# A parallel transformer layer on one core: the first weight chunk decoded in two stages, and tokens turned by DMA instead of TensorE

## What was changed

- Chunk 0 is decoded in two stages: its 512 columns of gate and up first, its 256 columns of down afterwards. Only chunk 0 has its scales spread by a matmul; the scales of the others come by DMA.
- The second batch's tokens are loaded and split earlier in the programs of all engines; in the shared phase the product of gelu and up is formed in slot n and no longer in slot n + 2, and its rounding in slot n + 1.
- From the third batch on, ScalarE and VectorE split the normalized tokens where they lie in SBUF, and a DMA transpose turns both pieces. TensorE transposes only the first two batches. The slots in TOKENS move: from 0-based batch 3 on they were 29, 42, 56, ... and become 40, 54, 67, ...
- The last five steps (LATE = 251) use ScalarE's gelu in one pass, and the very last low piece is formed by VectorE instead of GpSimd.

```diff
+LATE = STEPS * B - 5
 def token_slots():
-    slots = [-1, 0, 15]
-    for b in range(3, B):
-        first = max(STEPS * (b - 2) + 2, slots[-1] + 2)
-        slots.append(min(l + VALUES + 4 for l in LATENT if l + VALUES + 4 >= first))
-    return slots
+    return [-1, 0, 15] + [max(l + VALUES + 2 for l in LATENT if l + VALUES + 2 <= min(STEPS * b - 6, LATENT[b] - 4)) for b in range(3, B)]
+def stage_columns(s):
+    return (0, 0, FIRST_PART) if s == 0 else (0, FIRST_PART, 3 * S) if s == 1 else (s - 1, 0, 3 * S)
...
         # SyncE
+            def transpose_tokens(b):
+                sp.wait_ge(x_split, b + 1)
+                if b > 2:
+                    sp.wait_ge(gu_done, last_step(b - 3) + 1)
+                    sp.wait_ge(q_done, b - 2)
+                sp.dma_start_transpose(xT_both[:, b % 3].rearrange("p a t (c s) -> p (a t c) s", c=TT),
+                                       x_pieces[:, :, :, :, :].rearrange("p a t c d -> p (a t c d)")).then_inc(xT_loaded[b % 2], 16)
...
+                    if b > 1 and n == TOKENS[b] + 2:
+                        transpose_tokens(b)
...
         # ScalarE
             def tokens_hi(b):
-                if b > 2:
-                    act.wait_ge(gu_done, last_step(b - 3) + 1)
-                    act.wait_ge(q_done, b - 2)
+                if b > 1:
+                    if b > 2:
+                        act.wait_ge(xT_loaded[(b - 1) % 2], 16 * ((b - 1) // 2))
+                    act.wait_ge(xn_ready, TT * (b + 1))
+                    hi_piece(x_pieces[:, 0], xn[:, :, :].rearrange("p c (d t) -> p t c d", t=KT), 1.0, x_hi_done)
+                    return
...
-                if 2 * STEPS < n <= STEPS * B:
+                if 2 * STEPS < n <= LATE:
                     tanhs(n - 1)
-                if n < 2 * STEPS:
-                    gelus(n)
-                elif n < STEPS * B:
-                    squares(n)
-                if 2 <= n < 2 * STEPS + 2:
-                    intermediate_hi(n - 2)
+                if n < 2 * STEPS or LATE <= n < STEPS * B:
+                    gelus(n)
+                elif n < LATE:
+                    squares(n)
+                if n == 0:
+                    tokens_hi(1)
+                if 1 <= n <= 2 * STEPS:
+                    intermediate_hi(n - 1)
...
         # VectorE
+            def last_lo(n):
+                dve.wait_ge(i_hi_done, n - 2 * STEPS + 1)
+                nc.vector.tensor_tensor(i_lo[:, n % 4, :], inter[:, n % 3, :], i_hi[:, n % 4, :], ALU.subtract).then_inc(i_last, 1)
...
+                if n < 2 * STEPS:
+                    gated(n)
...
-                if 2 <= n < STEPS * B + 2:
+                if 2 * STEPS + 2 <= n < STEPS * B + 2:
                     gated(n - 2)
...
             shifted(0)
             valued(0)
             scaled(0)
+            stats(1)
             tokens_lo(0)
-            stats(1)
             moments(1)
+            weights_lo(0)
             shifted(1)
-            weights_lo(0)
             valued(1)
             scaled(1)
             shifted(2)
+            valued(2)
+            tokens_lo(1)
+            scaled(2)
+            weights_lo(1)
...
         # TensorE
+            def tokens_ready(b):
+                if b < 2:
+                    pe.wait_ge(x_split, b + 1)
+                else:
+                    pe.wait_ge(xT_loaded[b % 2], 16 * (b // 2))
...
-                    if b > 0 and n == TOKENS[b]:
+                    if b == 1 and n == TOKENS[b]:
                         transpose_tokens(b)
```

More of the change, by code:

```diff
@@ L43 @@
 PROBS = 5
-SPREAD = 3
+FIRST_PART = 512
 EPS = 1e-5
@@ L181, in layer @@
         pT = shared[:, 0:12 * S].bitcast(F16).rearrange("p (h c q) -> p h c q", h=KEPT, q=P)
-        sc_rows, give = sc[0:SPREAD * P // 16, SPREAD - 1, :], spread[0:SPREAD * P // 16, 0:SPREAD * P]
+        sc_rows, give = sc[0:P // 16, 0, :], spread[0:P // 16, 0:P]
         moved = sb("moved", [P, 2, 3 * S], I32)
@@ L204, in layer @@
         aw_loaded, aw_hi_done, aw_ready = [sem(f"aw_loaded{lot}") for lot in range(3)], sem("aw_hi_done"), sem("aw_ready")
-        pk_loaded = [sem(f"pk_loaded{c}") for c in range(CHUNKS)]
+        pk_loaded = [sem(f"pk_loaded{s}") for s in range(CHUNKS + 1)]
         sc_rows_loaded, sc_spread, give_ready = sem("sc_rows_loaded"), sem("sc_spread"), sem("give_ready")
         decode, value_ready = sem("decode"), sem("value_ready")
-        w_float = [sem(f"w_float{c}") for c in range(CHUNKS)]
+        w_float = [sem(f"w_float{s}") for s in range(CHUNKS + 1)]
         w_hi_done, w_ready = sem("w_hi_done"), sem("w_ready")
@@ L341, in _ @@
             load_tokens(0)
-            for c in range(SPREAD):
-                sp.dma_start(sc_rows[P // 16 * c:P // 16 * c + P // 16, :], scales[:, c, :]).then_inc(sc_rows_loaded, 16)
-            load_chunk(0)
+            sp.dma_start(sc_rows, scales[:, 0, :]).then_inc(sc_rows_loaded, 16)
+            load_first(0)
+            load_tokens(1)
+            load_first(1)
             load_chunk(1)
-            load_tokens(1)
             load_chunk(2)
@@ L436, in _ @@
             pool.wait_ge(const_ready, 1)
-            nc.gpsimd.tensor_copy(give[:, :].rearrange("k (j r) -> k j r", r=16),
-                                  ident[0:SPREAD * P // 16, 0:SPREAD * P // 16].rearrange("k (j one) -> k j one", one=1).to_broadcast([SPREAD * P // 16, SPREAD * P // 16, 16])).then_inc(give_ready, 1)
+            nc.gpsimd.tensor_copy(give.rearrange("k (j r) -> k j r", r=16),
+                                  ident[0:P // 16, 0:P // 16].rearrange("k (j one) -> k j one", one=1).to_broadcast([P // 16, P // 16, 16])).then_inc(give_ready, 1)
             for c0 in (0, 2 * P):
@@ L554, in slot @@
                         attention_hi(b)
-                    if b > 0 and n == TOKENS[b] + 1:
+                    if b > 1 and n == TOKENS[b] + 1:
                         tokens_hi(b)
@@ L567, in slot @@
                     exponentials(h)
-                if 2 * STEPS < n <= STEPS * B:
+                if 2 * STEPS < n <= LATE:
                     tanhs(n - 1)
-                if n % 4 == 2 and n // 4 + 2 < CHUNKS:
-                    weights_hi(n // 4 + 2)
-                if n < 2 * STEPS:
-                    gelus(n)
-                elif n < STEPS * B:
-                    squares(n)
-                if 2 <= n < 2 * STEPS + 2:
-                    intermediate_hi(n - 2)
+                if n < 2 * STEPS or LATE <= n < STEPS * B:
[6 more added lines that the diff above has]
+                    intermediate_hi(n - 1)
+                if n == 1:
+                    weights_hi(2)
+                if n % 4 == 0 and 4 <= n < 4 * CHUNKS - 4:
+                    weights_hi(n // 4 + 2)
                 for h in heads[:1]:
@@ L607, in _, with shifted @@
         def _(dve):
[L613 to L616, removed]
+            def shifted(s):
+                c, c0, c1 = stage_columns(s)
+                dve.wait_ge(pk_loaded[s], 16 if c == 0 else 16 * 2)
+                if s > 0:
+                    dve.wait_ge(value_ready, s)
                 for nibble, left in ((0, 28), (1, 24)):
-                    op = nc.vector.tensor_scalar(moved[:, nibble, :], pk[:, c % IN_FLIGHT, :], left, 3,
+                    op = nc.vector.tensor_scalar(moved[:, nibble, c0:c1], pk[:, c % IN_FLIGHT, c0:c1], left, 3,
@@ L629, in scaled, with valued @@
-            def scaled(c):
-                if c > 1:
[L632 to L636, removed]
+            def valued(s):
+                c, c0, c1 = stage_columns(s)
+                if s > 0:
+                    dve.wait_ge(w_float[s - 1], 1)
+                dve.wait_ge(decode, s + 1)
+                upper = moved[:, :, :].bitcast(U16).rearrange("p a (n two) -> p a n two", two=2)[:, :, c0:c1, 1]
+                nc.vector.tensor_scalar(value[:, :, c0:c1], upper, 0x8E00, None, ALU.bitwise_and).then_inc(value_ready, 1)
@@ L637, in scaled @@
+            def scaled(s):
+                c, c0, c1 = stage_columns(s)
+                if c > 1:
+                    dve.wait_ge(w_ready, s - 1)
+                dve.wait_ge(value_ready, s + 1)
+                if c == 0:
+                    dve.wait_ge(sc_spread, s + 1)
+                    row = so[:, c0:c1].rearrange("p (one n) -> p one n", one=1)
                 else:
                     row = sc[:, c % IN_FLIGHT:c % IN_FLIGHT + 1, :]
-                nc.vector.scalar_tensor_tensor(out=wf[:, c % 2], in0=value[:, :, :].bitcast(F16), scalar=VALUE_UP,
-                                               in1=row.to_broadcast([P, 2, 3 * S]),
-                                               op0=ALU.mult, op1=ALU.mult).then_inc(w_float[c], 1)
+                nc.vector.scalar_tensor_tensor(out=wf[:, c % 2, :, c0:c1], in0=value[:, :, c0:c1].bitcast(F16), scalar=VALUE_UP,
+                                               in1=row.to_broadcast([P, 2, c1 - c0]),
+                                               op0=ALU.mult, op1=ALU.mult).then_inc(w_float[s], 1)
```

(39 more changed lines are left out.)

65 lines of the change are left out of this document (31 added, 34 removed).

## The program it belongs to

```python
x = L0_attn_x                       # (16, 256, 256) float32
xn = layernorm(x)
# attention: 16 heads of 16, keys and values from a latent of 64, causal window of 128 plus 16 first tokens
q, latent = xn @ Wq, xn @ Wkv
k, v = latent @ Wk, latent @ Wv
attn = softmax(where(mask, q @ k.T * 16 ** -0.5, min))      # per head
attention = (attn @ v) @ Wo
# feed-forward: weights are packed 4-bit codes with a scale for each block of 32
Wg, Wu, Wd = dequant(gate), dequant(up), dequant(down)      # 2048x256, 2048x256, 256x2048
gate, up = xn @ Wg.T, xn @ Wu.T
inter = gelu_tanh(gate) * up
out = x + attention + inter @ Wd.T
```

## Baseline

| what | before |
|---|---|
| median of 3 runs | 723.23 us |
| profiled execution, its own time / its span | 722.26 / 720.5 us |
| PE (TensorE matmul) busy | 690.7 us, 96% of the span |
| DVE (VectorE) busy | 628.1 us, 87% |
| ACT (ScalarE) busy | 585.4 us, 81% |
| POOL (GpSimd) busy | 479.9 us, 67% |
| PE busy in each 100 us from 100 to 700 us | 97.57, 98.20, 99.08, 97.65, 97.44, 96.85 us |
| share of the DMA engines there | 0.82, 0.78, 0.83, 0.81, 0.74, 0.73 |
| DMA transposes of the probabilities | 128, median 3.7 us from issue to landing |
| DMA transposes of the row sums | 16, median 3.8 us |

### Its profile

The page is one execution under the profiler, slowest core; times in us unless marked ns, Lnnn a source line. Parts: engine busy times, 40 slices in busy tenths (PEclk is TensorE's granted clock), DMA queues, the critical chain, the costliest instruction groups (busy, mean ns, idle before and its releaser), DMA issues.

```text
span 720.5 us, 21658 instructions
## 1 busy us (share of the span) xinstructions
PE 690.7 (96%) x7340; PEld 582.1 (81%) x7340; DVE 628.1 (87%) x2301; ACT 585.4 (81%) x1922; POOL 479.9 (67%) x621
## 2 busy tenths in 40 slices
PE   6889999999999999999999999999999999999997
PEld 3678888878887878788888888888888887878886
DVE  8997389889989898989898988898889989888986
ACT  4545499888889888989898889898898888888962
POOL 4284457676767667677676766767686767666763
PEclk9999999999999999999999999999999999999999
DMA  5611449696968796779788776978786868586660
GB/s 177 178 45 37 127 97 197 143 185 120 215 140 156 173 195 111 184 162 197 143 143 208 169 151 151 186 156 175 162 173 125 210 118 178 125 192 147 107 130 15
DMA packets 264073, 108.16 MB, mean 150 GB/s; under 512 B 220676, under 2 KB 258052, under 8 KB 263964
## 3 DMA queue, kind: packets, MB, share of 16 engines
q1 hardware_dynamic: 263964, 106.80, 69.9%
HBM read 31.27 MB, written 20.97 MB: 73 GB/s over the span
## 4 chain that ended last, share of the span: by engine, by line
PE 62%; DVE 17%; issue 8%; POOL 8%; DMA 2%; ACT 1%; SPq 1%; DVEq 0%; POOLq 0%; ACTq 0%
PE gu L894 29%; PE acc L894 14%; PE so L894 5%; PE m L894 4%; PE so L1027 4%; PE r_ps L894 4%; POOL p_pieces L394 4%; POOL i_lo L387 3%; DVE probs L768 3%; DVE chain L781 3%; DVE i_hi L801 2%; DVE chain L775 2%; DVE inter L794 2%; DMA rT<-r_pieces 2%; PE m L929 1%
## 5 line engine op out<-in xcount | busy, mean ns | idle before, releaser
L387 POOL TENSOR_TENSOR i_lo<-inter,i_hi 128x256 f16<-128x256 f32 x256 | 182.2, 712 | 222.6 <-DVE i_hi L801 181.7
L520 ACT ACTIVATE probs<-probs,nmax 128x128 f32<-128x128 f32 (+1 forms) x512 | 230.1, 450 | 65.1 <-DVE nmax L768 62.4
L894 PE MATMUL gu<-xT_hi,w_hi 128*128 128x256 f16 x1024 | 239.6, 274 | 8.3 <-DVE xT_lo L644 3.3
L894 PE MATMUL gu<-xT_lo,w_hi 128*128 128x256 f16 x1024 | 239.0, 274 | 0.0
L394 POOL TENSOR_TENSOR p_pieces<-probs,p_pieces 128x384 f16<-128x384 f32 x256 | 234.4, 919 | 4.0 <-ACT p_pieces L460 1.9
L768 DVE CUSTOM_DVE_ANT_0 probs<-so,mask 128x128 f32<-128x128 f32 (+1 forms) x512 | 176.9, 352 | 52.4 <-PE so L894 46.7
L894 PE MATMUL gu<-xT_hi,w_lo 128*128 128x256 f16 x1024 | 154.5, 274 | 0.0
L460 ACT ACTIVATE p_pieces<-probs 128x384 f16<-128x384 f32 x256 | 131.3, 513 | 3.6
L894 PE MATMUL acc<-w_hi,i_hi 128*128 128x256 f16 x480 | 130.9, 273 | 1.2 <-POOL i_lo L387 0.9
L894 PE MATMUL acc<-w_hi,i_lo 128*128 128x256 f16 x480 | 130.8, 273 | 0.0
L894 PE MATMUL acc<-w_lo,i_hi 128*128 128x256 f16 x480 | 130.8, 273 | 0.0
(11 more groups left out here) (93 smaller groups left out, 950.6 us busy)
## 6 DMA issues: line engine op xcount, KB each, us to landing
q_rows<-q_pieces SPq DMA_DIRECT2D x16, 512.0 KB, 3.7
k_rows<-k_pieces SPq DMA_DIRECT2D x32, 256.0 KB, 3.0
q_stack<-q_rows SPq DMA_DIRECT2D x16, 512.0 KB, 4.6
k_stack<-k_rows SPq DMA_DIRECT2D x32, 256.0 KB, 4.2
x_in<-x SPq DMA_DIRECT2D x16, 256.0 KB, 3.3
x_res<-x SPq DMA_DIRECT2D x16, 256.0 KB, 4.3
out<-o_sb SPq DMA_DIRECT2D x15, 256.0 KB, 3.0
shared<-packed SPq DMA_DIRECT2D x8, 384.0 KB, 4.5
```

Of the source, the lines that this page charges most:

```text
L387: nc.gpsimd.tensor_tensor(i_lo[:, n % 4, :], inter[:, n % 3, :], i_hi[:, n % 4, :], ALU.subtract).then_inc(i_split, 1)
L520: op = nc.scalar.activation(probs[:, h % PROBS, c0:c1], probs[:, h % PROBS, c0:c1], ACT.Exp, bias=nmax[:, h % 4, t:t + 1], scale=-1.0, acc ...
L894: op = nc.tensor.matmul(out_, w, moving, start=begin and j == 0, stop=end and j == len(terms) - 1, skip_group_check=loose)
```

## On the chip

Run time went up by 0.61%.

The changed kernel takes 727.41 us (median of 6 runs, 727.01 to 728.88) against 723.19 us (722.83 to 724.68): the ratio is 1.0061, with a 95% interval of 1.0051 to 1.0071. It is slower by 4.2 us.

What follows compares the result with a forecast made beforehand. The prediction took TensorE as the bound in the long middle; gains of 4 (start) + 9 (transposes) + 1 (third batch's wait) + 1.5 (end) = 15.5 us, less 1 us, took 723.19 us to 708.5 us, range 703.5 to 715.

Steps and rivals of the forecast that it cites:

- The middle: Between start and end: fourteen batches lose four TensorE transposes each, 0.6 to 0.75 us per batch, 8.4 to 10.5 us, summed as 9.
- 1 us for a fuller VectorE and DMA: Whole kernel: a deduction of 1 us set against the 15.5 us of gains.
- The rival: Fourteen more DMA transposes delay probabilities or come late, stalling TensorE once or twice per batch: 727 us; slower by over 0.2%: 0.07.
- The start: Kernel start: third group of gate products near 18 us, about 5 us earlier; 4 us counted in the sum.
- the third batch's wait of about 1 us: Before 53.69 us: TensorE's wait for the third batch's normalized tokens goes, 1 us won.
- The charge of 1 to 2 us for a full VectorE: Start: VectorE, almost full until 50 us, may keep 1 to 2 us of the 5 us gain.
- The end: Last products, 714.09 to 716.42 us: one-pass gelu and the subtraction on VectorE take 1.5 us off.

## Afterwards

### Why the prediction was wrong

The forecast was 708.5 us with a range of 703.5 to 715; measured were 727.41 us. It added up gains at the start, in the middle and at the end. The middle is the stretch from the first attention head's maximum (the start of VectorE's first instruction for head 0, at 90.25 us before) to the last head's (693.10 us before).

**The middle (forecast: 9 us won by the loss of fourteen transposes, 7.7 us of it in this stretch, which has twelve; measured: 5.3 us lost). This is the step that failed, and the main cause of the outcome.** The forecast took PE as the bound of the middle and counted its transposes as time won. The work did go: the place of each transpose passes 0.48 to 0.58 us sooner, not 0.75 us, about 6.5 us for the twelve in this stretch. But the change also gave the statistics, the normalizing and the split of tokens other slots: nine slots behind a latent instead of eleven, so that they meet the slots in which GpSimd forms the attention's low piece and VectorE splits keys and values, and for batches 8 to 12 only 4 or 5 slots ahead of their use instead of 16. The forecast had no term for the slots, only 1 us for a fuller VectorE and DMA. With ten of the batches put back to the slots of before (29 to 164 instead of 40 to 175), still turned by DMA and with nothing else altered, the kernel took 718.38 us (ratio to the kernel before 0.9929, 0.9907 to 0.9950): 9.0 us less than the changed kernel, and the stretch between the first and last head's maximum fell from 608.12 to 597.94 us. With the tokens back on TensorE that stretch was 601.75 us and the kernel took 723.24 us. So the DMA turn was a good trade, about 4 us here, and its slots cost about 10 us.

How the slots cost is shown in part. TensorE waited for VectorE: of the 10.2 us, 6.4 us are waits for the heads' maxima and 3.3 us waits for products, less 2.5 us won back elsewhere. Five batches whose tokens stood 18 slots ahead of their use cost 2.9 us without any wait for turned tokens, so the work that shares a slot costs by itself. Five with a lead of 4 or 5 slots cost 7.5 us, of which 2.5 us are waits for turned tokens; the other 5 us are not divided between the shared slots and the short lead. VectorE's instructions were stretched: the low piece of the tokens took 1.0 to 1.4 us in seven batches instead of 0.68 us, 14.0 us for all fourteen instead of 10.2 us in the better slots. Rounding a product, 0.29 us for VectorE alone, took up to 1.28 us. In the trace, 24 roundings of the changed kernel last over 0.7 us, each beside a GpSimd instruction, and each ends 0.15 to 0.16 us behind the end of that instruction. The Trainium skill ("SBUF — State Buffer", Who interferes with whom) says that VectorE and GpSimd share a pair of SBUF ports as an exclusive lock, which blocks the later of the two until the first is done, for casts in a two-port mode and, against a GpSimd instruction that reads SBUF, for VectorE instructions with two SBUF inputs; the ends of these roundings agree. But the roundings are not what the slots cost: the kernel before has 21 of over 0.7 us, the kernel with the better slots has 24 as well, and all 224 take 90.1 us in the changed kernel and 89.4 us in that one. The same page's rule bears on the split: before it read one operand from PSUM and always took 0.68 us, now it reads both from SBUF. The share of the loss that is this lock, and not the plain crowding of three engines' queues, was not measured by itself.

**The rival (forecast: 727 us if the DMA transposes delay the probabilities or come late).** The time is nearly that by coincidence; the mechanism is another. (The forecast's 727 us follows from 1.3 us of stalls per batch in all; 1.3 us beyond the gain, as it says, would give about 736 us.) Waits of PE for turned tokens make up 2.5 us of the 10.2 us that the changed slots cost (2.2 us by the profile's own count of idle time). The DMA transposes of the probabilities landed after 4.0 us at the median instead of 3.7 us, and no wait of PE is put down to them. The better slots ran at a higher DMA share (0.90 against 0.85 from 300 to 400 us). Coming late is real where the lead is short: with the tokens turned by DMA in the slots of before for all batches, two or three slots were left for the last three, and they made PE wait 9.0 us.

**The start (forecast: third group of gate products 5 us earlier, 4 us kept; measured: 7.4 us earlier, nothing kept).** The first half was right. So was the reading of the third batch's wait of about 1 us: it went with the transposes, and their place passes 1.86 us sooner. The charge of 1 to 2 us for a full VectorE is the term that was too small: the gain was gone by slot 22, and the first head's maximum came 1.5 us late. VectorE does the same amount of work from 24 to 80 us (46.6 us after, 46.9 before), but starts the last chunk's low weights at 79.8 us instead of 70.4. TensorE's waits between 16 and 92 us rose from 5.5 to 12.5 us: 3.8 us for products, 2.8 us for low weights, 3.0 us for GpSimd's low pieces, and others. The change had also moved the decode of chunks 2 to 7 two to four slots later, and ScalarE's rounding of a chunk from ahead of its slot's gelu to behind it; the forecast had no term for either. In the timeline scaling, ScalarE's rounding and the low weights of a chunk now follow one another within about one slot, and a product of gelu and up waits for the gelu behind that rounding. Which of these matters most is not settled. With the products alone two slots later again, the kernel took 731.34 us; with the decode one slot earlier, the first head's maximum came 1.9 us sooner but the time was 726.92 us; with the decode in the old slots it was 730.80 us, and 727.33 us once the fourth chunk was loaded ahead of the attention weights (VectorE's 6.1 us wait for it went). With decode and products both in the old slots it was 734.08 us. None returned the 6 us, and in all of them, as in the changed kernel, ScalarE's rounding of a chunk came behind its slot's gelu and not ahead of it as in the kernel before; that order was not tried. All but the second of these runs also had TensorE at the lower of its two clock levels (1.2 GHz) for 3.4 to 13.6 us in this phase (the kernel before for 3.4 us, behind its wait of 3.34 us), and the changed kernel did not, so their times are no clean measure of the order alone.

**The end (forecast: 1.5 us won; measured: 1.2 us).** Right in size, and the chain of waits shows the forecast cause: the last down products run on in one piece of 3.29 us instead of waiting for a rounding and a GpSimd subtraction. No run changed the end alone.

### What to carry to other kernels

Work taken off a full engine is won only if what replaces it finds room on the others: look up, slot by slot, what VectorE, ScalarE and GpSimd already do where the new work lands, and try other slots before judging the idea: here the same work in other slots made 727.41 us into 718.38 us. In programs tied in order, a step placed just ahead of its use has no slack, and a gain at the start can be lost in the waits behind it: here 7.4 us were gone twenty slots later. Follow a milestone of every phase, not only the end. A DMA that replaces an on-chip transpose needs lead: here, of eight batches with a lead of four or five slots, two made TensorE wait, 2.5 us together; three with two or three slots made it wait 9.0 us. And a stretched instruction that looks like the culprit should be counted in the better kernel too: the stretched roundings were 24 in both.

### What the runs showed of the hardware that was not expected

A VectorE rounding from SBUF to SBUF that takes 0.29 us took 1.24 us beside a GpSimd instruction of 1.16 us, and ended 0.15 us behind it. A subtraction with both operands in SBUF took 0.68 us alone and up to 1.38 us beside GpSimd, and the long ones ended 0.54 to 0.55 us behind GpSimd's instruction; the one with an operand in PSUM never left 0.68 to 0.69 us. With turned tokens three times late, TensorE waited 3.25, 3.40 and 2.33 us, and from the end of each wait (within 0.6 us) its granted clock was at the lower of its two levels (0.50 or 0.51, 1.2 GHz) for 3.4 us. At the start, with two chunks' scales added as broadcast loads of 384 KB and some loads in another order, the query weights landed 10.0 us after their issue instead of 5.3 us, and the output weights after 13.4 us instead of 6.2 us; that the loads in flight stretch each other is likely, but no run changed one of them alone.
